# Cross attention of a fused decoder: order of the synchronous queue around the key parts' write, and GpSimd's start

### Which function is being tuned?

```python
Q = _split_heads(srcQ @ Wq + bq)
K = _split_heads(srcK @ Wk + bk)
V = _split_heads(srcV @ Wv + bv)
scores = jnp.einsum('bhqd,bhkd->bhqk', Q, K)
scores = jnp.where(mask == 0, jnp.float32(-10000.0), scores)   # the last layer has no mask and no such biases, and scales by 8 ** -0.5
attn = jax.nn.softmax(scores, axis=-1)
out = jnp.einsum('bhqk,bhkd->bhqd', attn, V)
...
return out @ Wo + bo
```

### Which lines change?

The wait for the landing of the key parts is taken out of `keys_in` and stands alone as `keys_there`. In each step the transfers of the first half of the next batch's maxima now stand between the write and that wait; before, they stood behind the fetch of the operands. TensorE turns these maxima round, and ScalarE evicts them, one head earlier. At the start of both layers GpSimd waits for the split of the first queries before it splits the second batch's keys, and in the first layer the second batch's mask row is made by VectorE, behind the first queries' split, and no longer by GpSimd.

```diff
--- before.py
+++ after.py
@@ -637,6 +637,8 @@
                 k = b.buf(ahead)
                 sync_wait(sp, *at(L, "split", splits(b.k + ahead + 1, masked)))
                 sp.dma_start(k_parts[k].rearrange("c p n -> p c n"), CB["kp"]).then_inc(of(L, "kw"), 16)
+
+            def keys_there(b, ahead):
                 sync_wait(sp, *at(L, "kw", b.n(16, 16 * ahead + 16)))
 
             def operand(b, ahead, half_):
@@ -702,6 +704,7 @@
             mask(zero, 0)
             mask(zero, 1)
             keys_in(zero, 0)
+            keys_there(zero, 0)
             before = {"x0": "a0", "x3": "a3"}[L]
             sp.wait_ge(*at(before, "scores", 2 + NB))
             sp.wait_ge(*at(L, "vzero", 2))
@@ -725,6 +728,7 @@
             sp.wait_ge(*at(L, "qf", 2))
             queries_out(1, NB)
             keys_in(zero, 1)
+            keys_there(zero, 1)
             sp.wait_ge(*at(L, "qw", 32))
             sp.wait_ge(*at(L, "ones", 32))
             sp.wait_ge(*at(L, "scores", 1))
@@ -746,10 +750,12 @@
                     mask(b, 3)
                 if b.k + 2 < NB:
                     keys_in(b, 2)
+                if b.k + 1 < NB:
+                    maxima(b, 1, 0)
+                if b.k + 2 < NB:
+                    keys_there(b, 2)
                     sync_wait(sp, *at(L, "t", b.n(3 * H, 3 * (H // 2))))
                     operand(b, 2, 0)
-                if b.k + 1 < NB:
-                    maxima(b, 1, 0)
                 if b.k + 3 < NB:
                     sync_wait(sp, *at(L, "k", b.n(PIECES_OF_STEP, BEFORE + PIECES_OF_STEP)))
                     context(b, 3)
@@ -864,7 +870,7 @@
                     if more and 2 <= h <= 4:
                         keys(b, 2, n(h - 1), h - 2)
                     if following:
-                        if h == 9:
+                        if h == 8:
                             turn_maxima(b, 1, n(4), 0)
                         if 10 <= h <= 12:
                             values(b, 1, n(h - 5), h - 10)
@@ -997,8 +1003,8 @@
             x_ready(pool, c, 1)
             for k in range(2):
                 pool.memset(CB["v"][k][:, :, :, DH:VW].rearrange("p t h d -> p (t h) d"), 1.0).then_inc(of(L, "vzero"), 1)
-            if masked:
-                mask_row_early(1, CB["mrow"][1][0:2])
+
+            pool.wait_ge(*at(L, "qf", 1))
             split_whole(1)
             if masked:
                 for j in range(3):
@@ -1090,7 +1096,7 @@
                                 first_part(b, 2, b.piece(h - 2), h - 3)
                         if more and masked and 4 <= h <= 6:
                             masked_first_part(b, h - 4)
-                        if following and h == 10:
+                        if following and h == 9:
                             maxima_out(b, 1, b.piece(4), 0)
                         if following and not masked and 11 <= h <= 13:
                             value_piece(b, b.piece(h - 6), h - 11)
@@ -1166,6 +1172,9 @@
             dve.wait_ge(*at(L, "q", 1))
             queries_apart(PS[:, 2, 0:S], 0, 1).then_inc(of(L, "qlink"), 1)
             split_queries(0, 1, 0)
+            if masked:
+                dve.wait_ge(*at(L, "m01", 2))
+                dve.tensor_scalar(CB["mrow"][1][0:2], CB["m01"][0:2], 0.0, wcol("maskab", 0)[0:2], ALU.is_equal, ALU.mult).then_inc(of(L, "mrow"), 1)
             dve.wait_ge(*at(L, "q", 3))
             queries_apart(PS[:, 0, 0:HALF - S], 1, NB // 2)
             queries_apart(bank(1), NB // 2, NB).then_inc(of(L, "qlink"), 1)
```

### What did one profiled run look like?

One profiled execution on the slowest core, in us unless ns is written; L12 is line 12 of the kernel. 1 busy time (PEld: TensorE's weight loads), 2 busy tenths in 40 slices (PEclk: granted clock), 3 DMA queues, 4 the chain that ended last, 5 costly groups with the idle time before them and its releaser, 6 DMA issues. The chain is left out here.

```text
span 2911.3 us, 45090 instructions
## 1 busy us (share of the span) xinstructions
PE 2321.9 (80%) x17705; PEld 1491.8 (51%) x17705; DVE 1899.9 (65%) x3193; ACT 1228.6 (42%) x2077; POOL 1033.0 (35%) x842
## 2 busy tenths in 40 slices
PE   5679999766586767889988999999973237999978
PEld 4536767422274643455544555555642233777743
DVE  6587767248855626766676767667626986777638
ACT  2325555542232344444534445454231112666655
POOL 3555541003401220555646454465631121222003
PEclk7669989875598768999999999999886666999979
DMA  2257563210020000000000000000001005666320
GB/s 106 54 109 132 111 109 53 85 71 0 0 62 15 0 28 18 18 8 18 8 18 8 18 25 8 8 8 8 8 1 61 0 16 105 104 113 106 49 110 6
DMA packets 53919, 129.85 MB, mean 45 GB/s; under 512 B 24484, under 2 KB 24484, under 8 KB 52444
## 3 DMA queue, kind: packets, MB, share of 16 engines
q1 hardware_dynamic: 53724, 127.16, 19.2%
HBM read 105.45 MB, written 20.69 MB: 43 GB/s over the span
## 5 line engine op out<-in xcount | busy, mean ns | idle before, releaser
L2729 POOL TENSOR_TENSOR arena<-arena,weights 120x800 f32<-120x800 f32 (+2 forms) x202 | 396.2, 2001 | 357.3 <-ACT weights L2357 357.3
L1081 ACT ACTIVATE weights<-ps 120x400 f32<-120x400 f32 (+1 forms) x768 | 336.9, 501 | 209.4 <-PE ps L811 205.6
L2175 PE MATMUL ps<-arena 128*120 128x400 f32 (+2 forms) x832 | 326.8, 516 | 57.4 <-DVE arena L2543 45.4
L2187 PE MATMUL ps<-arena 120*128 120x400 f32 (+2 forms) x832 | 319.1, 508 | 8.7 <-ACT arena L2367 8.7
L2543 DVE SCALAR_TENSOR_TENSOR arena<-ps,arena 120x800 f32<-120x800 f32 (+2 forms) x208 | 217.3, 1047 | 148.2 <-issue 121.9
L1127 DVE TENSOR_REDUCE squares<-ps 100x1 f32<-100x512 f32 (+1 forms) x384 | 229.1, 652 | 82.7 <-PE ps L798 82.2
L1127 DVE TENSOR_REDUCE residual<-ps 100x1 f32<-100x512 f32 (+1 forms) x384 | 226.4, 651 | 66.1 <-PE ps L798 65.8
L811 PEld LDWEIGHTS ps<-arena 101*120 101x120 bf16 (+1 forms) x3072 | 226.3, 143 | 72.0 <-DMA arena<-arena 17.2
L811 PE MATMUL ps<-arena 101*120 101x100 bf16 (+1 forms) x3072 | 236.0, 226 | 24.0 <-DMA arena<-arena 14.6
L798 PE MATMUL ps<-arena 98*100 98x512 bf16 (+3 forms) x768 | 242.8, 423 | 15.0 <-DVE residual L1127 7.1
L2175 PEld LDWEIGHTS ps<-arena 128*120 128x120 f32 (+2 forms) x832 | 150.6, 186 | 198.4 <-issue 93.0
(11 more groups left out here) (392 smaller groups left out, 3942.7 us busy)
## 6 DMA issues: line engine op xcount, KB each, us to landing
arena<-k_parts SPq DMA_DIRECT2D x192, 180.5 KB
arena<-ctx_in SPq DMA_DIRECT2D x24, 722.0 KB, 6.4
k_parts<-arena SPq DMA_DIRECT2D x16, 1083.0 KB, 4.7
arena<-stages_in SPq DMA_DIRECT2D x18, 512.0 KB, 3.8
arena<-mask_in SPq DMA_DIRECT2D x8, 722.0 KB, 4.1
weights<-ctx_in SPq DMA_DIRECT2D x8, 722.0 KB
weights<-packed_in SPq DMA_DIRECT2D x1, 4826.0 KB, 21.5
arena<-q_parts SPq DMA_DIRECT2D x192, 25.0 KB
```

The source lines that it names most:

```text
L1081: act.activation(pt[0:rows, 4 * g:4 * g + 4, :].rearrange("p t s -> p (t s)"), PS[0:rows, 3 + g, 0:4 * S], ACT.Exp).then_inc(of(L, "exp"), ...
L2175: mm = pe.matmul(PS[0:XROWS[t], k + a, c:c + UB2], yt[b % 2][:, XCOL[t]:XCOL[t] + XROWS[t]], B2["u"][:, int(t == LAT), a * UB2:(a + 1) * U ...
L2187: mm = pe.matmul(PS[:, a + 2 * (t == LAT), 0:UB2], y[b % 3][0:XROWS[t], t, :], s[0:XROWS[t], pos, a * UB2:(a + 1) * UB2], start=(pos == 0 ...
L2729: pool.tensor_tensor(a, a, B2["big"][0:XROWS[t]], ALU.subtract).then_inc(sem("x2_sub"), 1)
```

### What were the times without the change?

| | before |
|---|---|
| time, median of 3 runs | 2882.48 us (2878.84 to 2889.66) |
| profiled execution, its own time | 2913.14 us |
| span of its profile | 2911.3 us |
| TensorE matmul busy | 2321.9 us, 80% |
| VectorE busy | 1899.9 us, 65% |
| ScalarE busy | 1228.6 us, 42% |
| GpSimd busy | 1033.0 us, 35% |

### What did the forecast say?

The prediction took two waits in the first cross attention as setting its end: VectorE's slowed split and TensorE's waits for maxima. Gains of 5.5 + 14.6 + 4, about 24 us, gave 2859 us, range 2846 to 2873.

### Did it help?

Change in run time: -1.5%.

| | before | after |
|---|---|---|
| time, median | 2882.48 us (2878.84 to 2889.66) | 2842.36 us (2839.76 to 2853.47) |
| span of the profile | 2911.3 us | 2851.7 us |
| TensorE matmul busy | 2321.9 us | 2293.9 us |
| VectorE busy | 1899.9 us | 1872.6 us |
| ScalarE busy | 1228.6 us | 1228.4 us |

The ratio of after to before is 0.9852, with a 95% interval of 0.9824 to 0.9880: 40 us faster, where 24 were forecast.

What follows compares the result with a forecast made beforehand.

Steps and rivals of the forecast that it cites:

- VectorE's split of the first queries is slowed by GpSimd: Start of the first cross attention: split about 7 us forward, mask row costing VectorE up to 2 us; about 5.5 us left.
- GpSimd loses nothing by waiting: Start of the first cross attention: GpSimd's next operation waited for the keys until 147.8 us anyway, so holding it costs nothing.
- The six waits on the maxima vanish, 14.6 us: First cross attention, six step boundaries: maxima leave some 8 us earlier, operands hardly later; all TensorE's waits vanish, 14.6 us.
- the strongest way to no gain: Twelve boundaries: queue waits for maxima before fetching operands; if TensorE waits some 2 us each, time ends near 2882 us.
- Some 4 us more for the slow work behind the waits: First cross attention, behind the six waits: TensorE works slower for about one head; perhaps 4 us more gained.
- The last layer gains nothing: Last cross attention: it shows neither the slowed split nor the waits on the maxima, so no gain expected there.

### Why was the prediction right in its mechanism and wrong in its size?

**The main cause of the 40 us.** In the first cross attention TensorE no longer stops at the boundaries of the steps, and with the stops go the stretches in which it ran at 1.2 GHz. In the profiles this stage fell by 43.3 us: 7.5 us at its start, 12.9 us of waits (14.6 us on the maxima gone, 1.7 us on operands new), and the rest, by subtraction some 23 us, goes with TensorE's clock. The clock stood at 1.2 GHz for 51.2 us in six stretches at the six waits, and after the change for no time at all between the steps. TensorE was busy for 49.2 of the 51.2 us, and work that fills 49.2 us at half speed takes 24.6 us at full speed. Two kernels show that it is the stops that bring the slow stretches, though not each of them does. With the new order and the earlier turn but the old start, there was no slow stretch between the steps, and the kernel was 38 us faster. With the whole change and TensorE made to wait at each of the seven boundaries for VectorE's last row maxima, no transfer being late, 27.3 us at 1.2 GHz came back, and the stage took 23.2 us longer. The Trainium skill, "TensorE: Matmul & The Clock Gate", section "Terms", prices throttled time in the same way, by the share of the clock that is taken away; the table below shows that the runs agree to within 5 us.

The sum holds over all eight profiles of the first cross attention. "Late start" is by how much VectorE's row maxima begin later than in after (to 0.5 us). "Stops" are TensorE's waits at the step boundaries, on transfers or, in the kernel with deliberate stops, on VectorE. "Half-speed time" is the time at 1.2 GHz between the steps, and half of it is taken as its price.

| kernel | stage, us | late start | stops | half-speed time | stage less late start, stops and half of the half-speed time |
|---|---|---|---|---|---|
| before | 415.2 | 7.5 | 14.6 | 51.2 | 367.5 |
| before, second profile | 412.3 | 7.5 | 15.0 | 44.4 | 367.6 |
| new start alone | 395.9 | 0 | 13.2 | 27.3 | 369.0 |
| new order and earlier turn alone | 381.1 | 7.5 | 3.2 | 0 | 370.4 |
| changed in the first layer only | 378.6 | 0 | 4.5 | 3.4 | 372.4 |
| changed, turn one head later | 381.4 | 0 | 10.6 | 0 | 370.8 |
| changed, with deliberate stops | 395.0 | 0 | 10.4 | 27.3 | 371.0 |
| after | 371.8 | 0 | 1.7 | 0 | 370.1 |

What is left over is 367.5 to 372.4 us in all of them, while the stage itself ranges over 43 us. It is 367.5 to 369.0 us in the three with the old order and 370.1 to 372.4 us in the five with the new one; what makes this difference of 1 to 5 us is not shown. One part is that in the first row some 2.0 us of the half-speed time lie within the stops, and are counted twice.

Point by point:

- *VectorE's split of the first queries is slowed by GpSimd, and holding GpSimd back brings the row maxima forward by about 5.5 us.* Right, and a little short: 7.5 us. The 200-wide cast fell from 4.76 to 0.27 us, the subtraction from 2.93 to 0.37 us, and the mask row cost VectorE 0.95 us, not up to 2; with the new start alone, too, the row maxima began 7.0 us earlier. In the kernel before, the cast began at 143.06 and ended at 147.82 us, 0.1 us after GpSimd's mask row (142.56 to 147.70 us). The Trainium skill, "SBUF — State Buffer", section "Who interferes with whom", says that GpSimd shares a pair of ports with VectorE, that casts can need it, and that whoever comes second waits for the other's whole instruction. The trace agrees: the cast ends just after GpSimd's operation does.
- *GpSimd loses nothing by waiting.* Right: its next operation began at 147.88 us, where it was 147.82 us before, since it still waited for the keys.
- *The six waits on the maxima vanish, 14.6 us.* Right. But the prediction put it down to the order alone, and what carried it was the order of the queue together with the earlier turn of the maxima. With the change whole but the turn at the old head, the operands behind the maxima came late, 10.6 us of waits in the first layer and 8.4 us in the last. That was the danger named as the strongest way to no gain (the queue holding back the operands, some 2 us at each of twelve boundaries): it is real, at 1.6 to 1.9 us a boundary in the first layer, and one head of lead removed nearly all of it.
- *Some 4 us more for the slow work behind the waits.* This is the step that failed: the term of the sum was mis-sized, and it measured about 23 us. The prediction gives no working for it. It had looked at one boundary, where TensorE was slow for about one head, 3.4 us at 1.2 GHz; that was one of the two shortest of the six, the other four lasted 10.2, 10.2, 13.7 and 10.2 us. Even six of the shortest, at half their length, would have been 10 us. The granted clock over the steps, 0.91 from 203 to 495 us, was to be had before: a mean of 0.91 with two levels of 1.00 and 0.50 is 18% of 292 us at half speed, 53 us. Over each of the six slow stretches the clock reads 0.50, between them 1.00.
- *The last layer gains nothing.* Right, and it seems to lose a little. It was 5.7 us longer after. With its old code it took 366.6, 366.7 and 372.0 us in three executions, but the 372.0 us hold a slow stretch of 6.8 us near its end that the profile after does not have. Five steps of it, from the first boundary to the sixth, took 197.9 to 198.0 us in all four profiles with the old order and 200.0, 200.8 and 201.6 us in the three with the new order and the earlier turn. In these steps after has three stops of TensorE of 0.94 to 0.97 us for which its profile shows no wait. So 2 to 4 us are lost with the new order, and why is not shown.

**What stays open.** Which stops bring a half-speed stretch. In the kernel before all twelve of two profiles did (1.6 to 4.1 us). With the new start alone four of six waits of 1.6 to 3.0 us did; of seven deliberate stops of 1.5 us the first three did; of six waits of 1.6 to 1.9 us on the operands, with all of the change but the maxima turned at the old head, none did, and neither did the six of 0.6 to 2.0 us in the last layer of that kernel; but one of 2.0 us on an operand did, in the kernel that was changed in the first layer only. Length alone doesn't decide it, and nor does what was waited for; no run here separates what else does. That the price of the same stops differs from execution to execution also fits the 13 us that the new start alone gained in time, with an interval of 2 to 23 us, where the start itself is worth 7.5.

### What carries over to other kernels?

Where one queue issues all transfers in order, a wait for a landing is time in which others can be issued: put there what is needed soonest and is ready, and see to it that it is ready, or the wait for it holds back what stands behind it. A stop of a busy TensorE is to be priced with the granted clock of the whole stage, not with the stop and not with one boundary: here 14.6 us of stops went with 51.2 us at half speed. And an operation much longer in one place than its twin elsewhere (4.76 against 0.27 us) is a reason to look at what ran beside it.

### What did the runs show of the hardware?

Stops of TensorE as short as 1.5 us, behind tens of us of the same work at 2.4 GHz, were followed by up to 13.7 us at 1.2 GHz although TensorE was busy again at once; and stops of 1.6 to 1.9 us near the same boundaries, at a wait a little later in its program, by none in six, though one of 2.0 us at such a wait was followed by 3.4 us. The untouched cross attention of the third layer took 1089 to 1124 us in the profiles of these kernels with the same code, with a granted clock of 0.94 to 0.97, so a stage that the change doesn't touch can differ by 34 us between single profiles, nearly the 40 us that the change is worth.
